# Half of the whole-tile loads issued from ScalarE's queue instead of SyncE's, in a split-precision adjacency product

**Profiler page.** The page is one execution under the profiler, slowest core; times in us unless marked ns, Lnnn a source line. Parts: engine busy times, 40 slices in busy tenths (PEclk is TensorE's granted clock), DMA queues, the critical chain, the costliest instruction groups (busy, mean ns, idle before and its releaser), DMA issues.

```text
span 720.7 us, 8253 instructions
## 1 busy us (share of the span) xinstructions
PE 712.4 (99%) x3189; PEld 589.5 (82%) x3189; DVE 646.3 (90%) x574; ACT 519.4 (72%) x328; POOL 43.6 (6%) x20
## 2 busy tenths in 40 slices
PE   9999999999999999999999999999999999999996
PEld 7778888888888888888888888888888888888886
DVE  6879888888888889999999999999999999998996
ACT  7877777777777777767777767777767776777772
POOL 0112211111112200000000000000000000000000
PEclk9999999999999999999999999999999999999998
DMA  9999999999999999999999999999999999999990
GB/s 329 420 425 423 426 427 424 426 423 420 385 400 401 410 386 385 375 380 400 374 397 397 369 410 393 362 404 393 363 415 379 383 410 380 380 401 391 387 331 16
DMA packets 44967, 277.43 MB, mean 385 GB/s; under 512 B 5120, under 2 KB 5760, under 8 KB 13696
## 3 DMA queue, kind: packets, MB, share of 16 engines
q1 hardware_dynamic: 44784, 276.65, 96.8%
q10 hardware_dynamic: 144, 0.26, 0.1%
HBM read 272.70 MB, written 4.19 MB: 384 GB/s over the span
## 4 chain that ended last, share of the span: by engine, by line
PE 93%; DMA 4%; DVE 2%; ACT 1%; SPq 0%; issue 0%; DVEq 0%; ACTq 0%
PE sums L413 30%; PE sums L408 30%; PE sums L421 30%; DMA raw<-adj_l 3%; DVE a_lo L307 1%; PE turned L478 1%; DMA raw<-head_l 1%; ACT a_hi L248 1%; PE sums L463 0%; PE sums L457 0%; PE sums L454 0%; SPq L207 0%; DVE yT L315 0%; DVE stats L327 0%; DVE z L321 0%
## 5 line engine op out<-in xcount | busy, mean ns | idle before, releaser
L307 DVE TENSOR_TENSOR a_lo<-raw,a_hi 128x2048 fp32r<-128x2048 f32 (+2 forms) x274 | 587.4, 2159 | 65.4 <-ACT a_hi L248 63.4
L248 ACT ACTIVATE a_hi<-raw 128x2048 fp32r<-128x2048 f32 (+2 forms) x274 | 491.8, 1795 | 177.3 <-PE sums L413 160.4
L408 PE MATMUL sums<-a_hi,x_hi 128*128 128x512 f32 x1012 | 274.8, 391 | 1.0 <-ACT a_hi L248 1.0
L413 PE MATMUL sums<-a_lo,x_hi 128*128 128x512 f32 x1012 | 273.0, 390 | 0.2 <-DVE a_lo L307 0.2
L421 PE MATMUL sums<-a_hi,x_lo 128*128 128x512 f32 x1012 | 270.7, 389 | 0.0
L413 PEld LDWEIGHTS sums<-a_lo,x_hi 128*128 128x128 f32 x1012 | 190.0, 188 | 40.3 <-DVE a_lo L307 0.7
L421 PEld LDWEIGHTS sums<-a_hi,x_lo 128*128 128x128 f32 x1012 | 190.0, 188 | 39.9
L408 PEld LDWEIGHTS sums<-a_hi,x_hi 128*128 128x128 f32 x1012 | 188.8, 188 | 40.3 <-issue 1.1
L296 POOL TENSOR_TENSOR x_lo<-x_sb,x_hi 128x512 fp32r<-128x512 f32 x16 | 43.4, 2713 | 208.7 <-ACT x_hi L236 208.7
L359 DVE TENSOR_SCALAR o_sb<-z,moments,rstd 128x128 f32<-128x128 f32 x64 | 17.9, 341 | 0.1
L267 ACT ACTIVATE root<-moments,eps 128x4 f32<-128x4 f32 (+1 forms) x17 | 5.1, 297 | 17.6 <-DVE moments L332 17.6
(11 more groups left out here) (33 smaller groups left out, 42.1 us busy)
## 6 DMA issues: line engine op xcount, KB each, us to landing
raw<-adj_l SPq DMA_DIRECT2D x244, 1024.0 KB, 7.5
raw<-adj_l SPq DMA_DIRECT2D x16, 512.0 KB, 12.9
raw<-head_l SPq DMA_DIRECT2D x15, 256.0 KB, 5.3
x_sb<-x_l SPq DMA_DIRECT2D x15, 256.0 KB, 9.0
out_l<-o_sb SPq DMA_DIRECT2D x15, 256.0 KB, 7.9
raw<-head_l ACTq DMA_DIRECT2D x1, 256.0 KB, 3.0
out_l<-o_sb SPq DMA_DIRECT2D x2, 128.0 KB, 1.7
x_sb<-x_l SPq DMA_DIRECT2D x1, 192.0 KB, 3.0
```

Of the source, the lines that this page charges most:

```text
L248: act.activation(hi_of(t, cs), raw[:, t % RAW, cs], ACT.Copy).then_inc(hi_made, 1)
L307: vec.tensor_tensor(lo_of(t, cs), raw[:, t % RAW, cs], hi_of(t, cs).bitcast(F32), ALU.subtract).then_inc(lo_made, 1)
L408: pe.matmul(sums[:, bank], x_hi[:, k, c * F:(c + 1) * F], hi_of(t, c), start=(k == 0 and c == 0), stop=False)
L413: mm = pe.matmul(sums[:, bank], x_hi[:, k, c * F:(c + 1) * F], lo_of(t, c), start=False, stop=(t == final and c == CHUNKS - 1))
```

**Timings so far.**

| quantity | value |
|---|---|
| time, median | 722.35 us |
| profiled execution: time, span | 722.5 us, 720.7 us |
| TensorE (PE) busy | 712.4 us, 99% |
| VectorE (DVE), ScalarE (ACT) busy | 646.3 us, 90%; 519.4 us, 72% |
| PE busy in every 100 us from 100 to 700 us | 100.00 us |
| ScalarE's split of a whole tile | 1.92 us, most often after 0.80 us idle for PE |
| ScalarE waiting for PE, in all | 160.4 us, 210 times |
| ScalarE waiting for loads of adj, in all | 14.8 us, 27 times, longest 1.5 us |
| whole-tile loads: count, size, issue to landing | 244, 1024 KB, median 7.5 us |
| one 256 KB load of x on SyncE's queue, its issue | 0.43 us |
| chain that ended last | PE 93%, DMA 4%, DVE 2%, ACT 1% |

**Task.**

```python
hidden = x * W
y = x + adj @ hidden
mean, var = y.mean(-1), y.var(-1)
out = (y - mean) / sqrt(var + 1e-5)
```

**Change tried.** Of the whole tiles, those with an odd number are loaded from ScalarE's instruction stream. After its split of tile t, ScalarE waits until the low part of tile t-2 is made (which frees the raw buffer of tile t+4) and issues the load of tile t+4. SyncE's stream skips these tiles and keeps the even ones, x and the stores.

```diff
+AHEAD = 4
...
+    def loaded_by_scalar(t):
+
+        return FINE + HALVED <= t < TILES and t % 2 == 1
...
                 if g == 0:
                     load_x(k)
-                load(t)
+                if not loaded_by_scalar(t):
+                    load(t)
...
+            def load(t):
+                act.wait_ge(lo_made, made(t - RAW))
+                landed, _ = piece_landed(t, 0)
+                act.dma_start(raw[:, t % RAW], adj[t - FINE]).then_inc(landed, 16)
+
...
                 split_tile(t)
+                if loaded_by_scalar(t + AHEAD):
+                    load(t + AHEAD)
```

**Outcome.** The kernel needs nearly the same time, 0.41% more.

| | before | after |
|---|---|---|
| time, median | 722.32 us (722.12 to 722.70, 6 runs) | 725.37 us (724.34 to 726.66, 6 runs) |
| ratio | | 1.0041, 95% interval 1.0031 to 1.0052 |
| profiled execution: time, span | 722.5 us, 720.7 us | 724.84 us, 723.0 us |

A forecast was written before the change was run, and what follows sets the result against it. TensorE was taken to bind from 100 to 700 us, transfers only the start. 722.35 + 2.4 us for tile 12's delay, less a few tenths for the transfer's start, gave 724.5 us, between 722.2 and 726.2.

The forecast's parts named there:

- The steady part is free: From 100 to 700 us TensorE is busy throughout; loads issued 1.92 us later and issues of 0.43 us should cost nothing.
- Only the start is bound by transfers: At the start, tile 12's load, split and subtraction are on the chain; TensorE has no slack there, so delay reaches the end.
- the buffers cover what lands late after tile 12: After tile 12, a tile loads in about 2.4 us against 2.72 us of products; buffers cover pairs that land together.
- The size: At the start, tile 13 takes bandwidth from tile 12: 1.05 MB at 0.425 MB per us, about 2.4 us late.
- Tile 13 is issued when ScalarE has split tile 9: At the start, ScalarE issues tile 13 at 30.87 + 2.24 = 33.1 us, with tile 12 still behind tiles 10 and 11.
- Less a few tenths for the transfer's start: At the start, a deduction of a few tenths of a us from tile 12's delay of 2.4 us.

**Why the prediction was right.**

The forecast was 724.5 us, slower by 2.1 us; measured were 725.37 us, slower by 3.05 us (ratio 1.0041, interval 1.0031 to 1.0052). The main cause of the measured outcome is the one forecast: tile 13, loaded from a second queue, takes bandwidth from tile 12, the first tile loaded whole, for which TensorE is about to starve; tile 12 took 16.32 us from issue to landing instead of 13.86. With tile 13 alone moved to ScalarE's queue the kernel took 725.18 us, and with 104 later tiles moved and the early ones left in place 722.34 us, the time of the kernel before.

Step by step:

- *The steady part is free: loads do not bind there, and neither a later issue nor the issue on ScalarE costs anything.* Right. TensorE is busy throughout from 50 to 700 us after the change, and moving the odd tiles from 49 on gave a ratio of 1.0001 (0.9992 to 1.0011).
- *Only the start is bound by transfers, and tile 12 has no slack.* Right for tile 12: its landing took 16.32 us instead of 13.86, and its low part's products started 2.38 us later. Too narrow as a picture of the start: it is not tile 12 alone. With the second queue started at tile 15, tile 13 was late and the kernel took 724.70 us; started at tile 25, tile 24 was 2.9 us late, had 1.7 us to spare, and the kernel took 724.22 us. The prediction's step that the buffers cover what lands late after tile 12 holds in the changed kernel, where TensorE waits for no part of a tile after 47 us, but not at a fresh handover to a second queue.
- *The size: 1.05 MB at 0.425 MB per us, about 2.4 us.* Right (the quotient is 2.47): 2.46 us measured on tile 12's landing. With only the second half of tile 13 on the second queue tile 12 landed 1.02 us later than before, and the kernel took 724.03 us. And with no second queue, tile 13 merely issued ahead of tile 12, tile 12 landed 2.87 us late and the kernel took 727.56 us. So it is the order in which bytes arrive that costs, and the second queue is one way to change it. The Trainium skill, page "DMA: Bandwidth & Descriptors", section "Queues, rings and completion order", says that each DMA engine takes the queues that have work in turn, packet by packet. The landings agree that the two queues share: the later load no longer waits for the earlier one, and the sum stays at 423 to 425 GB/s; no run here shows the single packets.
- *Tile 13 is issued when ScalarE has split tile 9, at 33.1 us.* Off by a microsecond: the issue ran at 31.98 us, beside the split of tile 9's second half, not after it. The prediction also had only tile 12 delayed, and the second half of tile 11 was caught too (split at 39.01 us instead of 36.99). Whether an issue at 33.1 us would have spared it no run shows.
- *Less a few tenths for the transfer's start.* Wrong in sign for the median, and no run shows such a deduction: the profiled execution lost 2.34 us (724.84 against 722.5), the 2.4 us almost whole. Of the six executions after the change, three took 724.34 to 724.84 us at a mean granted clock of 0.997 to 0.999, and three took 725.89 to 726.66 us at 0.995. This fits a short fall of TensorE's clock after the longer hole, such as the trace showed in the kernel with tile 13 issued ahead of tile 12 (0.53 from 45.0 to 48.5 us after 3.44 us of idle, mean clock 0.995). In the changed kernel it was not seen in a trace, so for these three executions it is argued and not shown. Against it stands that with tile 13 alone moved TensorE's holes were as long (1.00 and 1.82 us; 0.98 and 1.86 us in the changed kernel), and yet all five executions had a mean clock of 0.997 to 0.999. The excess of the median over the sum stays open.

**What to carry to other kernels.**

With one queue the order of issue decides what is late: tile 13 issued ahead of tile 12 made tile 12 land 2.87 us later. So loads on it can be issued in the order of their need. A second queue did not add bandwidth where the first already filled it (425 and 423 GB/s with two, 421 and 429 with one); it let a later transfer share with an earlier one. Where the consumer waits for the earlier one, the delay is about the overtaking bytes over the bandwidth, less the slack of that one tile. Where loads run far enough ahead of the compute, the same move cost nothing.

A busy TensorE alone is no sign of that. In the kernel before it was busy throughout from 50 us on, yet with the odd tiles moved from tile 25 on (first such issue at 63.50 us) the kernel took 724.22 us, against 722.4 us before. The better sign here is what ScalarE, which makes the high parts from the loaded tiles, waits for: up to 79 us of the kernel before it mostly waited for loads, later mostly for products, and a second queue that started at 127 us was free. So look for the price of a second queue at the handover, not in the steady part.

**What the runs showed of the hardware.**

In the kernel with tile 13 issued ahead of tile 12, TensorE stood idle for 3.44 us, and its granted clock was then 0.53 over 3.5 us, with fours of products at 1.89 and 1.71 us instead of 0.91. After the changed kernel's two holes of 0.98 and 1.86 us the profiled execution showed a clock of 1.00. An issue on ScalarE's queue (0.33 us) ran beside an ACTIVATE, not behind it: the split that started at 127.13 us and the issue at 127.14 us did not delay each other (the split took its 1.92 us), and the next split came 2.72 us later, as without an issue. There ScalarE waits for products anyway; but in the changed kernel an issue at 42.60 us stood between two splits, at 42.49 and 44.30 us, that followed each other with no idle time.
